# Attention sums of a graph network: alpha as the scale of 16 small exponentials, and carry patterns made on GpSimd

**Profile.** One profiled execution on the slowest core, in us unless ns is written; L12 is line 12 of the kernel. 1 busy time (PEld: TensorE's weight loads), 2 busy tenths in 40 slices (PEclk: granted clock), 3 DMA queues, 4 the chain that ended last, 5 costly groups with the idle time before them and its releaser, 6 DMA issues. The chain is left out here.

```text
span 3572.9 us, 39423 instructions
## 1 busy us (share of the span) xinstructions
PE 2342.1 (66%) x11274; PEld 1790.7 (50%) x11274; DVE 2360.0 (66%) x5432; ACT 1311.6 (37%) x3317; POOL 2512.6 (70%) x2563
## 2 busy tenths in 40 slices
PE   1894004666656888882776997996666654567776
PEld 0221003444445777662665665664555543566776
DVE  4997854777766666657995442336888873256777
ACT  0001222333322232321222332332333325699997
POOL 5777777777776777762887777776777776777740
PEclk9997555555557778885566998996555665678777
DMA  5102643455442222221323549543444436122221
GB/s 109 27 14 50 165 114 94 127 134 133 129 111 55 63 64 63 65 62 33 84 80 94 157 149 109 153 142 120 116 118 112 116 98 183 29 61 67 67 68 54
DMA packets 276744, 338.38 MB, mean 95 GB/s; under 512 B 66161, under 2 KB 162164, under 8 KB 276508
## 3 DMA queue, kind: packets, MB, share of 16 engines
q1 hardware_dynamic: 200946, 296.09, 27.2%
q0 software_dynamic: 75584, 39.74, 9.6%
HBM read 185.99 MB, written 150.00 MB: 94 GB/s over the span
## 5 line engine op out<-in xcount | busy, mean ns | idle before, releaser
L2328 PE MATMUL banks<-l_terms,l_hot 128*128 x2350 | 396.4, 348 | 194.3 <-POOLq L2272 92.0
L419 POOL DMA_INDIRECT dest_ring<-x,dst_index x392 | 405.6, 1035 | 155.4 <-issue 118.9
L2328 PEld LDWEIGHTS banks<-l_terms,l_hot 128*128 128x128 f32 x2350 | 384.3, 261 | 207.1 <-issue 207.1
L419 POOL DMA_INDIRECT l1a_ring<-table,table_index x392 | 393.0, 1003 | 135.0 <-issue 119.2
L419 POOL DMA_INDIRECT l2b_ring<-table2b,table_index x392 | 386.5, 986 | 130.7 <-issue 119.3
L419 POOL DMA_INDIRECT l_ring<-table,src_index x392 | 379.6, 968 | 126.1 <-issue 119.2
L2276 POOL DMA_INDIRECT l_terms<-table,table_index x392 | 370.7, 946 | 136.8 <-issue 108.9
L419 POOL DMA_INDIRECT l2a_ring<-table,table_index x392 | 373.0, 952 | 122.5 <-issue 118.0
L2295 ACT ACTIVATE l_squares<-l_count,l_targets 128x128 bf16<-128x128 f16 x1175 | 359.0, 387 | 8.3 <-DVEq L2348 3.5
L1183 PE MATMUL banks<-ident,l_n_rows 128*128 128x128 f32 x196 | 53.6, 430 | 259.0 <-ACT l_n_rows L1151 259.0
L2362 DVE TENSOR_REDUCE banks<-banks 128x256 f32<-128x512 f32 x98 | 68.1, 695 | 188.9 <-PE banks L2328 188.8
(11 more groups left out here) (402 smaller groups left out, 6478.8 us busy)
## 6 DMA issues: line engine op xcount, KB each, us to landing
table<-dest_table SPq DMA_DIRECT2D x49, 264.0 KB, 3.4
l_n_h<-table SPq DMA_DIRECT2D x49, 264.0 KB, 3.0
dest_xin<-x SPq DMA_DIRECT2D x49, 256.0 KB
l_n_x<-x SPq DMA_DIRECT2D x49, 256.0 KB
nodes_after<-l_n_x SPq DMA_DIRECT2D x49, 256.0 KB
table<-l_n_out SPq DMA_DIRECT2D x49, 256.0 KB, 2.9
l1a_attr<-edge_attr SPq DMA_DIRECT2D x49, 256.0 KB
edge_gaps<-l1a_gap SPq DMA_DIRECT2D x49, 256.0 KB
```

Of the source, the lines that this page charges most:

```text
L419: pool.indirect_dma_start(out=ring[:, slot, q, :], out_offset=None, in_=table, in_offset=bass.IndirectOffsetOnAxis(ap=index[:, n * Q + q:n ...
L2328: last = pe.matmul(k.banks[:, bass.ds(out[n], PARTS * F)].rearrange("p (t f) -> p t f", t=PARTS), hot[:, b % HOTS, n, :], data, start=Fals ...
```

**Starting point.**

| what | before |
|---|---|
| median of 3 runs (lowest, highest) | 3579.12 us (3575.19, 3585.49) |
| the profiled execution's own time | 3574.72 us |
| its span | 3572.9 us |
| busy DVE, ACT, POOL, PE over the whole span | 66%, 37%, 70%, 66% |
| exponential in this stage (ACT) | 49 of 629 ns |
| product with alpha (POOL) | 49 of 1209 ns |
| the two carry patterns (DVE) | 268 and 353 ns, 47 of each in the stretch read |

**Reference program.**

```python
alpha = ee / jnp.maximum(denom[dst], 1e-09)
msg = jax.nn.softmax(en * r_feat * alpha, axis=-1)
g_agg = jax.ops.segment_sum(msg, dst, num_segments=n)
g_sum = jnp.sum(g_agg, axis=1)
rst = (feat + g_sum) @ W1 + b1
...
x = x + rst
h = jnp.maximum(_layernorm(x, axis=-1), 0.0)
```

**Change tried.** ACT no longer waits for POOL's product: it reads the loaded rows itself, and raises each of the 16 rows of a chunk by an instruction of its own, with that row's alpha (one number in each partition) as the scale. POOL's product goes, and the tile `scaled` with it. DVE makes the flags `goes_on` for all chunks once at the start of the stage; POOL turns a chunk's flags into both carry patterns with one product of 128x256, in place of DVE's two instructions. The next chunk's load is started after the exponential, not after the product.

```diff
@@ GpSimd
-                    for c in turn.late(0):
-                        pool.wait_ge(*k.e_loaded[c.place].at(c.uses + 1))
+                    for c in turn.late(2):
                         if c.again:
-                            pool.wait_ge(*k.raised.at(c.n - 1))
-                        pool.tensor_tensor(scaled[:, c.place, :, :], gap[:, c.place, :, :],
-                                           spread(flat(k.alpha[:, bass.ds(c.n, 1), :]), 2 * Q, F), ALU.mult
+                            pool.wait_ge(*k.carried.at(c.n - 1))
+                        pool.tensor_tensor(carries[:, c.place, :, :].rearrange("p w (g f) -> p w g f", f=F),
+                                           k.carry_base[:, FORWARD:FORWARD_BEFORE + 1, :].rearrange("p w (g f) -> p w g f", f=F),
+                                           goes_on[:, c.n, :, :].unsqueeze(3).to_broadcast([P, 2, GROUPS, F]), ALU.mult
                                            ).then_inc(k.weighted.sem, 1)
@@ ScalarE
-                        act.wait_ge(*k.weighted.at(c.n + 1))
+                        act.wait_ge(*k.e_loaded[c.place].at(c.uses + 1))
                         if c.again:
                             act.wait_ge(*k.rows_ready.at(c.n - 1))
-                        act.activation(raised[:, c.place, :, :], scaled[:, c.place, :, :], ACT.Exp
-                                       ).then_inc(k.raised.sem, 1)
+                        for n in range(2 * Q):
+                            last = act.activation(raised[:, c.place, n, :], gap[:, c.place, n, :], ACT.Exp,
+                                                  scale=k.alpha[:, c.n, n:n + 1])
+                        last.then_inc(k.raised.sem, 1)
@@ TensorE
-                        pe_carry(pe, k, s, c.n, s.last(c.place), carry[c.place])
+                        pe.wait_ge(*k.weighted.at(c.n + 1))
+                        pe.wait_ge(*k.scanned_alone.at(c.n + 1))
+                        pe.matmul(carry[c.place], carries[:, c.place, 0, :], s.alone[:, SPAN - 1:SPAN], start=True, stop=False)
+                        pe.matmul(carry[c.place], carries[:, c.place, 1, :], s.last(c.place), start=False, stop=True
+                                  ).then_inc(k.carried.sem, 1)
@@ VectorE
+                order.note(dve.tensor_tensor(goes_on[:, :, 0, :], k.first_all[:], k.last_col[:, 1:NC + 1].unsqueeze(2).to_broadcast([P, NC, GROUPS]),
+                                             ALU.is_equal))
+                order.note(dve.tensor_tensor(goes_on[:, :, 1, :], k.first_all[:], k.last_col[:, 0:NC].unsqueeze(2).to_broadcast([P, NC, GROUPS]),
+                                             ALU.is_equal))
                 order.settle(dve.memset(s.sums[:], 0.0))
+                dve.sem_inc(k.planned.sem, 1)
...
-                        dve_scan_alone(dve, k, s, c.n, columns[c.place])
+                        dve.wait_ge(*k.columns_ready.at(c.n + 1))
+                        dve.tensor_tensor_scan(s.alone[:], k.same[:, c.n, 0:SPAN], columns[c.place], 0.0, ALU.mult, ALU.add
+                                               ).then_inc(k.scanned_alone.sem, 1)
@@ SyncE
-                            sp.wait_ge(*k.weighted.at(c.n + 1))
+                            sp.wait_ge(*k.raised.at(c.n + 1))
                             fetch(c.n + RING, c.place)
```

More of the change, by code:

```diff
@@ L1600, in layer1_sums @@
         gap = sb("gap", [P, RING, 2 * Q, F])
-        scaled = sb("scaled", [P, RING, 2 * Q, F])
+        carries = sb("carries", [P, RING, 2, P])
+        goes_on = sb("goes_on", [P, NC, 2, GROUPS])
         raised = sb("raised", [P, RING, 2 * Q, F])
@@ L1621, in _ @@
                 pool.wait_ge(*k.prepared.at(1))
+                pool.wait_ge(*k.planned.at(1))
                 for turn in skewed(NC, LATEST):
@@ L1733, in layer1_sums @@
     k.prepared.close(1)
+    k.planned.close(1)
     close_sums(k)
```

**Outcome.** The edit cost 2.6% of the run time.

The kernel got slower: 3672.8 us in the median, against 3578.6 us for the kernel before, a ratio of 1.026 (95% interval 1.0242 to 1.0278). The profiled execution has a span of 3668.3 us, 95.4 us more than before.

The account below looks back on a forecast made before the run. The prediction took the stage's turn, with VectorE full and looping with ScalarE, as the bound: 7.12 us against 4.88, 45 x 2.24 = 101 us, plus perhaps 5 for the first four turns, giving 3685 us, range 3645 to 3730.

Parts of the forecast that it names:

- a loop of one turn: VectorE's sum and centring, ScalarE's copy, squares and 16 small exponentials, then the next sum: 7.12 us a turn against 4.88.
- The length of a pass: On ScalarE, one small exponential of a 32-element row with a number per partition: about 0.22 us, 16 of them 3.5 us.
- The rest of the loop: VectorE and ScalarE steps besides the 16 exponentials: 2.81 us to centring's end, 0.75 copy and squares, 0.06 before the sum.
- Sum to the end of centring: VectorE's part of the turn, without the two carry patterns: 3.25 - 0.44 = 2.81 us.
- the hand-over: From ScalarE's last small exponential to VectorE's next sum of exponentials: 0.06 us.
- The first four turns: Turns at the stage's start, before the whole chain of waits applies: perhaps 5 us added in all.
- The gain that was set against it: VectorE without the two patterns sets the turn at 4.44 us; kernel 22 us earlier, at 3557 us; chance of faster 0.04.
- The condition: For VectorE to set the turn at 4.44 us: ScalarE's 16 small exponentials take no longer than about 1.2 us.

**Why the prediction held, and which of its numbers were off.**

**The main cause is the place of the 16 passes in a loop of one turn.** A turn is one step of every engine, each for another chunk of 1024 edges. ScalarE does its steps in the order written: the copy and the squares of an old chunk first, which wait for VectorE's centring in the same turn, and only then the exponentials of the newest chunk, for whose sum VectorE's next turn waits. The prediction read that loop from the turn before and said that the passes would lengthen it. They did: the turn went from 4.88 to 6.92 us and the stage from 253.3 to 349.2 us, 95.9 us more, which covers the whole loss of 94 us. With the same 16 passes ahead of the copy and the squares (and GpSimd's product ahead of its root) the turn was 4.51 us and the kernel took 0.9959 of the time before; with GpSimd's order alone altered the turn stayed at 6.92 us and the ratio at 1.0256. The passes are not too much work for ScalarE: 3.48 us of them and the copy and squares fit into a turn of 4.51 us, in which ScalarE was still idle for 0.40 us. They lose when ScalarE and VectorE wait for each other. ScalarE's order without GpSimd's was not run.

**The length of a pass was forecast well, from rows of another layer.** The prediction took 0.31 us from eight activations of 128 elements with a number per partition, and took off 96 elements at 0.9 ns: 0.22 us, 3.5 us for 16. In the profile after, 16 take 3.48 us. That the row chosen also had a number per partition mattered: with a constant scale (alpha left out) the 16 passes took 2.00 us and the loss was 31 us in a single run, so a row without one would have given too little. On this the Trainium skill, page "ScalarE: Activation LUTs", section "What ACT_TABLE_LOAD costs", says that an activation with constant scale and bias takes 186 ns and 0.833 ns for each element, that a number per partition adds about 93 ns, and that neighbours overlap by about 93 ns. An estimate from these figures is 213 and 306 ns for a pass of 32 elements. The traces agree: the means measured are 213 ns with the constant and 306 ns with alpha.

**The rest of the loop was 0.2 us too long in the sum.** The prediction had 7.12 us for the turn, and 6.92 were measured. Sum to the end of centring is 2.73 us, not 2.81; the passes start 0.67 us after the centring and not 0.75, since they begin 0.10 us before the squares end; the hand-over is 0.04, not 0.06; the passes 3.48, not 3.5. So 0.08 us come from the squares' end being added where the passes start sooner, and most of another 0.08 from VectorE's scan of the chunk alone, which shrank to 0.63 us from 0.68. Over 45 turns the 0.2 us make 9 of the 12 us between 3685 forecast and 3673 measured. The first four turns added 3.1 us, where 5 were put down.

**The gain that was set against it was too large.** The prediction gave VectorE 4.44 us for a turn without the two patterns, and 22 us less for the kernel if the 16 passes took no more than about 1.2 us. With one pass in place of 16 (alpha left out) VectorE is busy for the whole of most turns, but a turn takes 4.51 us, or 4.66 in about every third, and the kernel gains 15 us. Taking out 0.44 us of instructions is not all that happens to a full engine: in the turns of 4.51 us its output product took 0.72 to 0.75 us beside the new product on GpSimd, against 0.60 before. The condition was too loose as well: with passes of 1.2 us the prediction's own loop would be 2.81 + 0.75 + 1.2 + 0.06 = 4.82 us, and VectorE would set the turn at 4.44 us only if the passes took 0.82 us or less.

**What looked like a cause and was none.** The longest idle time of the stage after is TensorE's weight load, 158.7 us put down to GpSimd's patterns. With the 16 passes alone, and the patterns on VectorE as before the change, that idle time was 184.3 us and the kernel took 1.0329 of the time before, more than the whole change. An engine off the loop is idle for what the loop leaves over. The patterns by themselves, with the product still on GpSimd, cost 10 us (1.0029).

**What to carry to other kernels.**

When one instruction is cut into many small ones, look first for a loop between engines that it stands in: follow each engine's written order from the operation to its next turn, and add up what waits in turn, not what each engine has to do. If the pieces stand in such a loop, the cheap remedy may be the order: work that needs nothing of this turn goes ahead of work that waits for it. Here that, on ScalarE and GpSimd together, turned a loss of 2.6% into a gain of 0.4% (interval 0.2% to 0.6%). For the price of a small instruction take a row of the same form, operands included, and use the distance between starts.

**What the runs showed of the hardware.**

A number per partition as the scale costs ScalarE 93 ns a pass: 306 ns with it and 213 without, and from start to start (3.48 - 0.306) / 15 = 0.212 us against (2.00 - 0.213) / 15 = 0.119 us. It makes up 1.48 of the 3.48 us of the 16 passes, more than the 32 elements do: an estimate for those is 16 x 32 x 0.9 ns = 0.46 us, since an activation takes 0.40 us for 256 elements and 0.63 for 512 in the kernel before.

VectorE's output product, of two SBUF tensors, did not keep one length: its median was 602 ns before, 399 ns after, when GpSimd was idle beside it, and 721 ns with the passes ahead of the copy and the squares. In the turn shown of that run GpSimd's pattern product ends at 1760.93 + 0.61 = 1761.54, and the output product, started at 1761.11, ends at 1761.83, 0.29 us later. In the turn read of the kernel before it ended 0.28 us after GpSimd's product with alpha (1764.62 and 1764.34):

```profile
1763.11 1.23 POOL L1642 TENSOR_TENSOR l1b_scaled<-l1b_gap,alpha 128x512 f32<-128x512 f32 x1
...
1764.02 0.60 DVE L1703 SCALAR_TENSOR_TENSOR l1b_out<-l1b_ln_centred,l1b_ln_inv 128x256 f32<-128x256 f32 x1
```

With the patterns on GpSimd and one exponential behind its product, VectorE's centring, also of two SBUF tensors, took 0.74 us in a turn where it started inside the pattern product, against 0.42 in the next, and ended 0.29 us after that product:

```profile
1758.34 0.61 POOL L1645 TENSOR_TENSOR l1b_carries<-carry_base,l1b_goes_on 128x256 f32<-128x256 f32 x1
1758.50 0.74 DVE L428 SCALAR_TENSOR_TENSOR l1b_ln_centred<-l1b_ln_total,l1b_x 128x256 f32<-128x256 f32 x1
```

The Trainium skill, page "SBUF — State Buffer", section "SBUF: two separate sides", says that VectorE, with two inputs in SBUF, and a GpSimd instruction that reads SBUF share a pair of ports which the one that starts first holds for its whole instruction, while the other is blocked. The three cases agree with that, since VectorE's instruction started second and ended only after GpSimd's had, at nearly the same distance. No run here takes the sharing away by itself, so this remains a reading of the timelines.
